# Attention in a vision block: queries loaded by half images and copied per block, keys exchanged four heads at a time

**Profile.** How to read it: one execution, slowest core, us unless ns; L and a number is a source line. 1 busy time by engine, 2 the same in 40 slices (tenths; PEclk the granted TensorE clock), 3 DMA queues, 4 the chain that set the end, 5 groups by cost and what they waited for, 6 DMA issues and landing times. The chain is left out here.

```text
span 4321.8 us, 129961 instructions
## 1 busy us (share of the span) xinstructions
PE 3721.5 (86%) x45413; PEld 1870.9 (43%) x45413; DVE 2867.2 (66%) x6885; ACT 2765.4 (64%) x4675; POOL 1880.9 (44%) x1519
## 2 busy tenths in 40 slices
PE   7880289989998998999899989998998999859997
PEld 4550144434443444444444444443444444436664
DVE  5667367766766676677666766775767677636664
ACT  1220177767776776777677767776777677636663
POOL 1115244444444444444444444444444444425555
PEclk9995599999998999999999999999999999979998
DMA  3431488888887888788888878888888788657884
GB/s 100 123 110 36 90 179 193 194 193 189 195 191 185 190 190 198 181 193 195 186 191 189 190 182 194 193 194 188 194 189 194 187 192 194 159 148 192 195 191 101
DMA packets 430147, 753.43 MB, mean 174 GB/s; under 512 B 216071, under 2 KB 336824, under 8 KB 362568
## 3 DMA queue, kind: packets, MB, share of 16 engines
q1 hardware_dynamic: 395400, 713.07, 70.1%
q0 software_dynamic: 28608, 33.86, 4.3%
q10 hardware_dynamic: 6016, 5.08, 0.4%
HBM read 123.85 MB, written 94.18 MB: 50 GB/s over the span
## 5 line engine op out<-in xcount | busy, mean ns | idle before, releaser
L909 POOL TENSOR_TENSOR p_f_l<-p_by_query,p_f_h 128x1024 f16<-128x1024 f32 x512 | 1094.2, 2137 | 1211.7 <-DVE p_f_h L1137 1210.4
L1141 DVE TENSOR_REDUCE p_mx<-p_ps_a 128x1 f32<-128x512 f32 x1024 | 701.9, 685 | 237.1 <-PE p_ps_a L1395 233.2
L1374 PE MATMUL p_ps_s<-p_keys,p_q_s 96*32 96x512 f16 x8192 | 645.0, 392 | 166.9 <-ACT p_by_head L993 70.2
L993 ACT COPY p_by_head<-p_ps_s 128x1024 f32<-128x1024 f32 x512 | 518.4, 1013 | 374.5 <-DMA p_by_query<-p_by_head 199.4
L1037 ACT ACTIVATE p_p<-p_ps_a,p_st 128x512 f32<-128x512 f32 x1024 | 699.0, 689 | 45.5 <-DVE p_st L1146 30.0
L1189 DVE COPY p_pt<-p_ps_t 128x1024 f32<-128x1024 f32 x512 | 621.5, 1214 | 71.0 <-PE p_ps_t L1408 71.0
L997 ACT ACTIVATE p_by_head<-p_ps_s 128x1024 f32<-128x1024 f32 x512 | 524.9, 1025 | 182.6 <-PE p_ps_s L1374 177.5
L1408 PE MATMUL p_ps_t<-p_ident,p_p 128*128 128x128 f32 x4096 | 569.6, 283 | 25.1 <-DVE p_q_s L1234 21.3
L1395 PE MATMUL p_ps_a<-p_dd,p_mixer 64*64 64x512 f32 x4096 | 563.9, 621 | 0.0
L1408 PEld LDWEIGHTS p_ps_t<-p_ident,p_p 128*128 128x128 f32 x4096 | 447.1, 143 | 257.7 <-issue 175.6
L1004 ACT ACTIVATE p_dd<-p_by_query 128x1024 f32<-128x1024 f32 x512 | 541.0, 1057 | 1.3 <-DMA p_by_query<-p_by_head 1.3
(11 more groups left out here) (214 smaller groups left out, 5296.5 us busy)
## 6 DMA issues: line engine op xcount, KB each, us to landing
p_by_query<-p_by_head SPq DMA_DIRECT2D x4096, 128.0 KB, 2.4
p_wt<-weights_d SPq DMA_DIRECT2D x78, 512.0 KB, 4.1
p_rows<-sorted_d SPq DMA_DIRECT2D x39, 520.0 KB, 6.2
p_q_s<-parts_d SPq DMA_DIRECT2D x384, 32.0 KB, 1.8
p_keys<-parts_d SPq DMA_DIRECT2D x24, 512.0 KB, 7.5
h_d<-p_hc SPq DMA_DIRECT2D x64, 128.0 KB, 1.7
v_d<-p_vs SPq DMA_DIRECT2D x64, 128.0 KB, 1.9
parts_d<-p_qt_hi SPq DMA_DIRECT2D x64, 128.0 KB, 2.4
```

The costliest lines, as they stand in the source:

```text
L909: nc.gpsimd.tensor_tensor(f_l[:, k], by_query[:, t, 0], f_h[:, k], ALU.subtract).then_inc(fl_done.sem, 1)
L993: nc.scalar.copy(by_head[:, pb, hq, 0], ps_s[:]).then_inc(d_out.sem, 1)
L1141: nc.vector.tensor_reduce(mx[:, g % 2, x:x + 1], ps_a[:, g % 2, x], AX_X, ALU.max).then_inc(mx_done.sem, 1)
L1374: last_mm = pe.matmul(ps_s[i * HD:(i + 1) * HD, mh], q_s[:, g // 4, kind, g % 2 * 4 + i, g // 2 % 2 * HD:(g // 2 % 2 + 1) * HD], keys[:, g ...
```

**Starting point.**

- median of three runs: 4321.52 us (4310.76 to 4327.2)
- the profiled execution's own time: 4323.71 us
- its span: 4321.8 us
- mean granted TensorE clock: 0.944
- TensorE busy: 3721.5 us (86%)
- VectorE, ScalarE, GpSimd busy: 2867.2, 2765.4, 1880.9 us
- SyncE's DMA queue: 395400 packets, 713.07 MB, 70.1% of 16 engines
- packets under 512 B: 216071 of 430147
- loads of `q_s`: 384 of 32 KB, 1.8 us from issue to landing
- loads of `keys`: 24 of 512 KB, 7.5 us from issue to landing

**Reference program.**

```python
q, k, v = (qkv[0], qkv[1], qkv[2])
qgr, _ = jnp.linalg.qr(q)
kgr, _ = jnp.linalg.qr(k)
attn_grass = jnp.einsum('bhnd,bhmd->bhnm', qgr, kgr) ** 2 * grassman_scale
dots = jnp.einsum('bhnd,bhmd->bhnm', q, k)
attn_eucl = dots * scale
attn_riem = dots ** 2 * riem_scale
a = jnp.concatenate([attn_eucl, attn_riem, attn_grass], axis=1)
a = (a - bn_mean[:, None, None]) * inv + bn_beta[:, None, None]
a = jnp.einsum('oc,bcnm->bonm', conv_w, a) + conv_b[None, :, None, None]
a = jax.nn.softmax(a, axis=-1)
out = jnp.einsum('bhnm,bhmd->bhnd', a, v)
```

**Modification.** The queries of half an image (512 columns) are loaded into a new buffer `q_raw`, in rows of 1 KB, and GpSimd copies 64 columns at a time from there into `q_s`, in groups 1 and 3 of the block before. The first half of the next image is loaded in group 0 of an image's last block, the second half in group 3 of its first block. The keys of the next image are loaded in two sets of four heads, each with its own semaphore and each after the last product that reads those heads.

```diff
@@ -647,6 +647,7 @@
         shift_c = m.sb("shift_c", [P, 1])
         keys = m.sb("keys", [3 * HD, H, N], F16)
         v = m.sb("v", [P, NT, C])
+        q_raw = m.sb("q_raw", [3 * HD, H, N], F16)
         q_s = m.sb("q_s", [3 * HD, 2, 2, H, P // 2], F16)
         pm = m.sb("pm", [3 * HD, H, HD], F16)
         by_head = m.sb("by_head", [P, 2, 2, 2, 2, 512])
@@ -711,9 +712,10 @@
         fold = m.ctx.enter_context(nc.semaphore("p3_fold"))
         powed = m.count("powed")
         shift_mm = m.count("shift_mm")
-        k_in = m.count("k_in", 16 * 3)
+        k_in = [m.count(f"k_in{hq}", 16 * 3) for hq in range(2)]
         v_in = m.count("v_in", 16)
-        q_in = [m.count(f"q_in{hf}", 16 * 3) for hf in range(2)]
+        q_in = m.count("q_in", 16 * 3)
+        q_set = m.count("q_set")
         d_mm = m.count("d_mm")
         g_mm = m.count("g_mm")
         mix_mm = m.count("mix_mm")
@@ -786,15 +788,17 @@
 
         @block.sync
         def _(sp):
-            def queries(b, nb, hf):
-
-                col = sp.snap(nb * P + hf * 64) if not isinstance(nb, int) else nb * P + hf * 64
+            def queries(b, hf):
+
+                c = slice(hf * 512, (hf + 1) * 512)
                 for j, part in enumerate((0, 1, 0)):
-                    sp.dma_start(q_s[j * HD:(j + 1) * HD, hf, 0], dr["queries"][ds(b, 1), part, :, :, ds(col, 64)]).then_inc(q_in[hf].sem, 16)
-
-            def keys_of(b):
+                    sp.dma_start(q_raw[j * HD:(j + 1) * HD, :, c], dr["queries"][ds(b, 1), part, :, :, c]).then_inc(q_in.sem, 16)
+
+            def keys_of(b, hq):
+
                 for j, part in enumerate((0, 0, 1)):
-                    sp.dma_start(keys[j * HD:(j + 1) * HD], dr["keys"][ds(b, 1), part]).then_inc(k_in.sem, 16)
+                    sp.dma_start(keys[j * HD:(j + 1) * HD, hq * 4:(hq + 1) * 4], dr["keys"][ds(b, 1), part, :, hq * 4:(hq + 1) * 4]
+                                 ).then_inc(k_in[hq].sem, 16)
 
             def piece_of(b, r):
 
@@ -817,23 +821,23 @@
                 for i, hq in ((0, 0), (2, 1), (0, 1), (2, 0), (1, 0), (3, 1), (1, 1), (3, 0)):
                     sp.dma_start(by_query[hq * 4 + i::H, t], by_head[i * HD + slot:(i + 1) * HD:2, pb, hq]).then_inc(turned_in[t].sem, 16)
 
-            def work(b, nb, blk, follow, first=False, enter=False, last=False):
+            def work(b, nb, blk, follow=None, first=False, enter=False, last=False):
 
                 if isinstance(blk, int):
                     blk0, blk1 = blk - 1, blk + 1
                 else:
                     blk0, blk1 = sp.snap(blk - 1), sp.snap(blk + 1)
                 for g in range(NG):
-                    if g == 0 and not last:
-                        sp.wait_ge(g_mm.sem, g_mm.done(blk * NG + 3))
+                    if g == 0 and follow is not None:
+
+                        sp.wait_ge(q_set.sem, q_set.done(2 * blk - 7))
                         sp.sem_inc(pass_s, 1)
-                        queries(*follow, 0)
-                    if g == 2 and not last:
-                        sp.wait_ge(g_mm.sem, g_mm.done(blk * NG + 7))
-                        sp.sem_inc(pass_s, 1)
-                        if isinstance(follow[1], int) and follow[1] == 0:
-                            keys_of(follow[0])
-                        queries(*follow, 1)
+                        queries(follow, 0)
+                    if g == 2 and follow is not None:
+                        for hq in range(2):
+                            sp.wait_ge(g_mm.sem, g_mm.done(blk * NG + 6 + hq))
+                            sp.sem_inc(pass_s, 1)
+                            keys_of(follow, hq)
                     if not (last and g >= 4):
                         gather(*((blk, g + 4) if g < 4 else (blk1, g - 4)), True)
                     if g == 1:
@@ -842,6 +846,11 @@
                         sp.wait_ge(pv_mm.sem, pv_mm.done(blk - 1))
                         sp.sem_inc(pass_s, 1)
                         sp.dma_start(v[:], dr["v"][ds(b, 1)]).then_inc(v_in.sem, 16)
+                    if g == 3 and enter:
+
+                        sp.wait_ge(q_set.sem, q_set.done(2 * blk - 1))
+                        sp.sem_inc(pass_s, 1)
+                        queries(b, 1)
                     if g == 4 and not first:
 
                         sp.wait_ge(h_done.sem, h_done.done(blk - 1))
@@ -857,17 +866,20 @@
                 return out[ds(blk, 1)].rearrange("t p c -> p t c")
 
             def image(b, first=False, last=False):
-                work(b, 0, b * NT, (b, 1), first=first, enter=not first)
+                work(b, 0, b * NT, first=first, enter=not first)
                 with sp.Fori(1, NT - 1) as nb:
-                    work(b, nb, b * NT + nb, (b, sp.snap(nb + 1)))
-                follow = None if last else ((sp.snap(b + 1) if not isinstance(b, int) else b + 1), 0)
+                    work(b, nb, b * NT + nb)
+                follow = None if last else sp.snap(b + 1) if not isinstance(b, int) else b + 1
                 work(b, NT - 1, b * NT + NT - 1, follow, last=last)
 
             for stores in (piece_out, out_set):
                 stores.start(sp)
-            queries(0, 0, 0)
-            keys_of(0)
-            queries(0, 0, 1)
+            queries(0, 0)
+            keys_of(0, 0)
+            keys_of(0, 1)
+
+            sp.wait_ge(q_in.sem, q_in.done(0))
+            queries(0, 1)
             sp.dma_start(v[:], dr["v"][ds(0, 1)]).then_inc(v_in.sem, 16)
             h_of(0)
             for g in range(4):
@@ -884,6 +896,9 @@
 
         @block.gpsimd
         def _(pool):
+            for hf in range(2):
+                pool.wait_ge(q_in.sem, q_in.done(0))
+                nc.gpsimd.tensor_copy(q_s[:, hf, 0], q_raw[:, :, hf * 64:(hf + 1) * 64]).then_inc(q_set.sem, 1)
             nc.gpsimd.memset(pm_all[:, B * CK:], 0.0)
             nc.gpsimd.memset(half[:], -0.5).then_inc(pool_set.sem, 1)
             nc.gpsimd.memset(eps[:], EPS).then_inc(pool_set.sem, 1)
@@ -902,6 +917,14 @@
                     pool.sem_inc(pass_g, 1)
                 nc.gpsimd.tensor_copy(pm[:].rearrange("p (g i) n -> p g i n", g=CK), pm_all[:, ds(b * CK, CK)]).then_inc(pm_set.sem, 1)
 
+            def queries(nb, n, half, hf, before):
+
+                pool.wait_ge(q_in.sem, q_in.done(half))
+                if before is not None:
+                    pool.wait_ge(d_mm.sem, d_mm.done(before))
+                pool.sem_inc(pass_g, 1)
+                nc.gpsimd.tensor_copy(q_s[:, hf, 0], q_raw[:, :, ds(nb * P + hf * 64, 64)]).then_inc(q_set.sem, 1)
+
             def low_parts(s, t, k, second):
                 if second:
                     pool.wait_ge(mix_mm.sem, mix_mm.done(s - 2))
@@ -952,8 +975,15 @@
                 nc.gpsimd.tensor_tensor(parts[:, 1], piece[:], parts[:, 0], ALU.subtract).then_inc(piece_lo.sem, 1)
 
             def body(blk, first, last):
+                if isinstance(blk, int):
+                    nb, half = (blk + 1) % NT, (blk + 1) // 4
+                else:
+                    half = pool.snap((blk + 1) // 4)
+                    nb = pool.snap((blk + 1) % NT)
                 for g in range(NG):
                     s = blk * NG + g
+                    if g in (1, 3) and not last:
+                        queries(nb, 2 * blk + 2 + g // 2, half, g // 2, blk * NG + (3, 7)[g // 2])
                     if not (last and g == NG - 1):
                         low_parts(s + 1, (g + 1) % 4, (g + 1) % 2, g or not first)
                     if g == 0 and not first:
@@ -1342,7 +1372,7 @@
 
             def made_ready(n, hf, blk, bank, s):
 
-                pe.wait_ge(q_in[hf].sem, q_in[hf].done(blk))
+                pe.wait_ge(q_set.sem, q_set.done(n))
                 pe.wait_ge(pm_set.sem, pm_set.done(blk))
                 if s is not None:
                     pe.wait_ge(pt_done.sem, pt_done.done(s))
@@ -1363,9 +1393,9 @@
                         pe.wait_ge(new_lo.sem, new_lo.done(2 * blk + g // 4))
                 else:
                     if g % 4 == 0:
-                        pe.wait_ge(q_in[g // 4].sem, q_in[g // 4].done(blk))
-                    if g == 0:
-                        pe.wait_ge(k_in.sem, k_in.done(blk // NT))
+                        pe.wait_ge(q_set.sem, q_set.done(2 * blk + g // 4))
+                    if g < 2:
+                        pe.wait_ge(k_in[g].sem, k_in[g].done(blk // NT))
                     if not start:
                         pe.wait_ge(g_out.sem, g_out.done(u - 1))
                 pe.sem_inc(mix_gate, 1)
```

**Estimate beforehand.** TensorE was taken to set the attention stage's pace, busy 3102 of 3430 us, so only its idle time could be won: 4321.5 - 40 (keys) - 35 (gathers) + 10 (bursts, start) = 4256 us, range 4205 to 4315.

**Effect.** Run time went down by 1.7%.

The change made the kernel faster: 4247.55 us (median of four runs, 4241.11 to 4255.88) against 4322.6 us before, a ratio of 0.9832 with a 95% interval of 0.9805 to 0.9859, so about 75 us.

The account below looks back on a forecast made before the run.

Parts of the forecast that it names:

- the bursts and the start: Added cost: bursts of 768 KB ahead of gathers, and the kernel's start, perhaps 10 us together.
- Half the bytes, 5 us at each change of image and 1 us for the clock: TensorE's seven key waits: half the keys land in about 5.5 us, saving 35 us, 40 us with the clock.
- The clock's term: TensorE's products running at a lower clock after each key pause: about 1 us saved at each of seven changes of image.
- Releasing the first four heads one group earlier buys under 1 us: Key loads at a change of image: the in-order queue reaches them only after sixteen gathers, so early release gains under 1 us.
- GpSimd's wait of about 5 us at an image's last block, mostly covered by the wait for the keys: GpSimd waits some 5 us for the new half image of queries; the remaining key wait should cover most of it.
- The gathers, 35 us: Query loads hold the queue 1.35 to 2.03 us ahead of gathers; TensorE's 70.2 us behind L993 shrinks by about 35 us.
- packets of 128 bytes: Form of each half block's query load, which holds the queue ahead of gathers; now only twice an image.
- Copies, 0.7 us each, hidden: Two added GpSimd copies a block, estimated 0.7 us each, 1.4 us a block, placed where GpSimd mostly waits for f_h.
- Slower because the second key set lands late: Nothing won at the keys while bursts hold the gathers: about 4350 us; slower by over 0.5% given 0.08.

**Why the prediction was right.**

The main cause of the gain is the exchange of the keys in halves. With the keys split alone the attention stage lost 42.7 of the 70.2 us that the whole change takes from it; with the queries changed alone it lost 5.6. The rest, 22 us, appears only when both are there.

The forecast of 4256 us took 40 us off for the keys and 35 us for the gathers, and added 10 us for the bursts and the start; 4247.55 us were measured. In the profiles the seven stretches in which the keys are exchanged gave 38.3 us and those without an exchange 31.7 us, and 2.1 us were lost ahead of the stage (a stretch runs from VectorE's product of values and denominators in one block to that of the next). That the terms come out so close is in part luck: TensorE was to go on waiting some 30 us for the keys, with GpSimd's new wait hidden under it. It waits 2.3 us for the keys and 22.4 us on GpSimd at the exchanges, and the two errors cancel.

**Half the bytes, 5 us at each change of image and 1 us for the clock: right in its sum, 40 us.** The stretch with the exchange went from 59.91 to 53.97 us, 5.9 us, seven times. With the keys split alone and both sets issued as late as before it was already 54.71 us, and TensorE's wait for the keys 33.2 us instead of 65.6: half the bytes land early enough for the first four heads, and the other half arrives in time behind it. But what TensorE waits for after the whole change is not the keys (2.3 us in all) but GpSimd, some 3.2 us at each exchange. The clock's term was sized too large: over the seven stretches TensorE's idle time fell by 35.8 us and its busy time by 2.5 us (337.8 to 335.3), where 7 were counted on. At the one exchange that was read closely in both traces it gave nothing: the granted clock stood at 0.50 (1.2 GHz) for 3.4 us of work behind the 3.3 us pause and for 3.5 us of work behind the 9.4 us one. The Trainium skill (TensorE: Matmul & The Clock Gate, Part 1) knows these two states and the idle engine's fall to the lower one, and the trace agrees, with 0.50 behind both pauses.

**"Releasing the first four heads one group earlier buys under 1 us": the step that failed.** It is true of the keys alone: 54.59 us with the early release, 54.71 without. With the queries changed too it is worth 6 us at each exchange: with both key sets issued after the last product the changed kernel took 4284.41 us instead of 4247.55, its stage 33.5 us longer. The prediction reasoned from the queue's order before, where the loads ahead of the keys end only half a us before the last product with old keys does (1709.47 and 1709.96). It overlooked that the new wait on GpSimd moves that product back, so that the queue reaches the first set 4.3 us ahead of its start. The early release is what lets the key load run under GpSimd's wait.

**GpSimd's wait of about 5 us at an image's last block, mostly covered by the wait for the keys: right that the two overlap, but the other way round.** It was 7 us (49.2 us in seven waits), and TensorE lost 22.4 us behind it; the keys land under this wait. With the half image loaded five groups earlier, in the block before, GpSimd's wait went, TensorE waited 21.5 us for the keys instead, and the stage kept its length (3118.3 against 3118.8 us). Without the early release of the keys nothing covers it: with both key sets issued after the last product TensorE paid 24.4 us for GpSimd and 33.2 us for the keys, and with the queries changed alone the exchange stretch grew to 63.97 us.

**The gathers, 35 us: near in size, the cause shown only in part.** TensorE's wait behind ScalarE's eviction of kind 0 fell by 31.6 us, and the stretches without an exchange gave 31.7 us together (sums over the stage: 9.1 in those right after an exchange, 10.3 in the next ones, 12.3 in all others). That the two numbers are alike is chance: other waits of TensorE rose, that behind the other eviction by 9.3 us and that behind VectorE's step of the multiplied queries by 15.3, and in those stretches its idle time fell by 21 us and its busy time by 11. The queue is where the load was taken off: before, SyncE's queue waited 0.4 us in 195 us of blocks inside an image; after, 12.4 us in 193. Six small loads a block put back in the same place, with an eighth of the bytes, cost the stage 28.8 us: 16 right after the exchange, 11 in the exchange and 4 in the stretches behind. So the queue's place explains the 9.1 us right after an exchange and some of the 10.3. Inside an image those small loads cost nothing, though they filled the queue again, but they also took 0.3 us a block less of its time than the old loads (42.4 against 42.7 us of recorded instructions). So of the 0.46 us a block there most may be the queue's time too; whether it is, or the packets of 128 bytes had a part, was not shown.

**The packets themselves freed little of the DMA engines.** The prediction named packets of 128 bytes beside the queue's time. Packets under 512 B fell from 216071 to 112775, but the queue's packets took 70.1% of 4321.8 us before and 70.8% of 4253.9 us after, 3030 and 3012 us. The Trainium skill (DMA: Bandwidth & Descriptors, Specifications) wants at least 512 B in a transfer for full rate; here that rule bears on 18 us of the engines' mean time; whether these had a part in the length of a block is not shown. Nearer is what the Trainium skill (DMA: Bandwidth & Descriptors, Rules for kernel authors) says of spreading DMAs over several issuing engines, that it "only saves sequencer issue time": in this kernel that time was short (0.4 us of waits in 195 us), though no run here moved loads to another engine.

**Copies, 0.7 us each, hidden: right.** They took 606 ns, and TensorE's eight waits on GpSimd's sum lie at the seven changes of image and at the stage's end, none inside an image. Of the 10 us for the start and the bursts of 768 KB the start took 2.1; the bursts were not measured by themselves, but when one of the two of an image was moved into the block before, that stretch grew by 1.4 us.

**Slower because the second key set lands late: did not happen.** Seven changes of image had one wait for keys between them, 2.3 us.

**What to carry to other kernels.**

When a buffer that is in use all the time must be exchanged as a whole, split the load by the order of its first use: the consumer then waits for the first part alone, and the other parts land behind its work. Ask of each new wait what it will lie under or push back; here an early release that was worth 0.1 us alone was worth 6 us an exchange beside the other half of the change. Where a DMA queue shows no waits over many blocks, count its issues times their length against the block: fewer issues can then buy time even when the bytes stay the same. Here six small loads a block, put back, cost 28.8 us, all of it near the changes of image.

**What the runs showed of the hardware that was not expected.**

A pause of TensorE of 3.3 us was followed by as deep a fall of the granted clock (0.50) as one of 9.4 us, and by about as much work at the lower clock (3.4 and 3.5 us). A load issue took about the same time on SyncE's queue whatever its size: medians of 0.333 us for 32 KB and 0.352 us for 4 KB in rows of 128 bytes, and 0.350 us for 256 KB in rows of 1 KB. And the experts' stage, which no edit touched, took about 520 us in four profiles and about 541 us in the other four; why was not tried.
